# A fused attention and mixture-of-experts layer: one scaling, the gate matrix and the first turned tiles moved

## The diff under test

Tile 0 is scaled before the statistics of piece 2 on VectorE. Two constant matmuls are issued ahead of the wait for W1; the one in the wait for exp is gone, and the matmul that turns the gate matrix stands in its place, into another bank. Its two copies on VectorE move in front of the reciprocal of the denominator. The denominator's matmuls and carried(0) come before inside(1). The first two xf tiles are each signalled, turned into a bank of their own and cast by themselves; tiles 2 and 3 stay together. VectorE's low parts follow the same three pieces.

```diff
--- before.py
+++ after.py
@@ -29,7 +29,7 @@
 
 
 XN_ACT, XN_DVE = (1, 5), (0, 2, 3, 4, 6, 7)
-WARM_START, WARM_WEIGHT, WARM_ATT, WARM_NORM = 12, 1, 2, 1
+WARM_START, WARM_HIDDEN, WARM_ATT, WARM_NORM = 12, 2, 2, 1
 
 XW_ACT = (2, 3)
 
@@ -157,9 +157,11 @@
         ps_hid = bank[4:8]
         ps_score = first_two[:].rearrange("p (t r) -> p t r", t=2 * TILES)
         ps_top = [bank[2], bank[4]]
-        ps_prefix, ps_sums, ps_den, ps_gwt = bank[3], bank[4], bank[5], bank[3]
+        ps_prefix, ps_sums, ps_den, ps_gwt = bank[3], bank[4], bank[5], bank[0]
         ps_num = [bank[6], bank[7], bank[2], bank[1]]
-        ps_xft = bank[5:7]
+
+        ps_xft = [bank[5][:, 0:P], bank[3][:, 0:P], bank[6][:, 0:PW]]
+        xft_cols = [slice(0, P), slice(P, PW), slice(PW, OWN)]
 
         ps_y = [bank[0], bank[2]]
         ps_shared = bank[4]
@@ -283,9 +285,9 @@
             nc.scalar.copy(select[:], select_f[:]).then_inc(s["select_set"], 1)
 
 
-            for p in range(2):
-                act.wait_ge(s["xft_ps"], p + 1)
-                nc.scalar.copy(xft_hi[:, piece(p)], ps_xft[p][:, 0:PW]).then_inc(s["xft_hi_set"], 1)
+            for q in range(3):
+                act.wait_ge(s["xft_ps"], q + 1)
+                nc.scalar.copy(xft_hi[:, xft_cols[q]], ps_xft[q]).then_inc(s["xft_hi_set"], 1)
             act.wait_ge(s["dn_in"], 16)
             nc.scalar.copy(dn_hi[:], dn[:]).then_inc(s["dn_hi_set"], 1)
 
@@ -428,9 +430,9 @@
             plus_eps1(0)
             spread1(1)
             plus_eps1(1)
-            spread1(2)
             shift(0)
             scaled(0)
+            spread1(2)
             plus_eps1(2)
             scaled(2)
             scaled(3)
@@ -503,6 +505,9 @@
             dve.wait_ge(s["prefix_set"], 1)
             nc.vector.tensor_scalar(prefix[:, 1:TILES], ps_sums[:, 0:3 * SUM_W:SUM_W], prefix[:, 0:1], None,
                                     ALU.add).then_inc(s["prefix_set"], 1)
+            dve.wait_ge(s["gwt_ps"], 1)
+            nc.vector.tensor_copy(gwt_hl[:, 0:E], ps_gwt[:, 0:E])
+            nc.vector.tensor_copy(gwt_unit[:], ps_gwt[:, 0:E]).then_inc(s["gwt_dve"], 1)
             dve.wait_ge(s["den_ps"], 1)
             nc.vector.reciprocal(inv_den[:], ps_den[:, 0:TILES]).then_inc(s["inv_den_set"], 1)
             dve.wait_ge(s["inv_den_set"], 1)
@@ -524,9 +529,8 @@
             def normalize2(p):
                 dve.wait_ge(s["rstd2_set"], p + 1)
                 for t in piece_tiles(p):
-                    last = nc.vector.tensor_scalar(xf[:, t, :], att[:, t, :], bn2[:, t, MEAN:MEAN + 1], rstd2[:, t:t + 1],
-                                                   ALU.subtract, ALU.mult)
-                last.then_inc(s["xf_set"], 1)
+                    nc.vector.tensor_scalar(xf[:, t, :], att[:, t, :], bn2[:, t, MEAN:MEAN + 1], rstd2[:, t:t + 1],
+                                            ALU.subtract, ALU.mult).then_inc(s["xf_set"], 1)
 
             attend(0)
             attend(1)
@@ -536,10 +540,10 @@
             attend(3)
             spread2(1)
             plus_eps2(1)
-            def input_low(p):
-
-                dve.wait_ge(s["xft_hi_set"], p + 1)
-                nc.vector.tensor_tensor(xft_lo[:, piece(p)], ps_xft[p][:, 0:PW], word(xft_hi[:, piece(p)]),
+            def input_low(q):
+
+                dve.wait_ge(s["xft_hi_set"], q + 1)
+                nc.vector.tensor_tensor(xft_lo[:, xft_cols[q]], ps_xft[q], word(xft_hi[:, xft_cols[q]]),
                                         ALU.subtract).then_inc(s["xft_lo_set"], 1)
 
             normalize2(0)
@@ -552,15 +556,11 @@
             nc.vector.tensor_scalar(norm2_floor[:], norm2[:], 4 * NORM_EPS ** 2, None,
                                     ALU.max).then_inc(s["norm2_set"], 1)
             normalize2(1)
-
-            dve.wait_ge(s["gwt_ps"], 1)
-            nc.vector.tensor_copy(gwt_hl[:, 0:E], ps_gwt[:, 0:E])
-            nc.vector.tensor_copy(gwt_unit[:], ps_gwt[:, 0:E]).then_inc(s["gwt_dve"], 1)
             dve.wait_ge(s["gwt_dve"], 1)
             nc.vector.tensor_tensor(gwt_hl[:, E:2 * E], gwt_unit[:], word(gwt_hl[:, 0:E]),
                                     ALU.subtract).then_inc(s["gwt_set"], 1)
-            input_low(0)
-            input_low(1)
+            for q in range(3):
+                input_low(q)
 
             def product(c):
                 dve.wait_ge(s["silu_set"], c + 1)
@@ -683,6 +683,7 @@
             pe.wait_ge(s["ident_set"], 1)
             turn_xn(0)
             turn_xn(1)
+            keep_warm(WARM_HIDDEN, 7)
             pe.wait_ge(s["w1_in"], 16)
             hidden(0)
             turn_xn(2)
@@ -709,7 +710,8 @@
             top(1)
             summed(2)
             summed(3).then_inc(s["prefix_ps"], 1)
-            keep_warm(WARM_WEIGHT, 5)
+            pe.wait_ge(s["gw_diag_set"], 1)
+            mm(ps_gwt[:, 0:E], gw[:], gw_diag[:], start=True, stop=True).then_inc(s["gwt_ps"], 1)
 
 
             pe.wait_ge(s["weight_set"], 2)
@@ -735,12 +737,12 @@
 
             pe.wait_ge(s["upto_set"], 1)
             inside(0)
-            inside(1)
             pe.wait_ge(s["ones_set"], 1)
             pe.wait_ge(s["before_set"], 1)
             mm(ps_den[:, 0:TILES], ones[:], before[:], start=True, stop=False)
             mm(ps_den[:, 0:TILES], upto[:], weight[:, TILES:2 * TILES], start=False, stop=True).then_inc(s["den_ps"], 1)
             carried(0)
+            inside(1)
             carried(1)
             inside(2)
             carried(2)
@@ -748,6 +750,9 @@
             carried(3)
 
 
+
+            pe.wait_ge(s["gwt_dve"], 1)
+
             def residual(p):
                 pe.wait_ge(s["att_set"], PIECE_TILES * (p + 1))
                 for t in piece_tiles(p):
@@ -756,20 +761,16 @@
 
             residual(0)
             keep_warm(WARM_ATT, 4)
-            pe.wait_ge(s["gw_diag_set"], 1)
-            mm(ps_gwt[:, 0:E], gw[:], gw_diag[:], start=True, stop=True).then_inc(s["gwt_ps"], 1)
             residual(1)
             keep_warm(WARM_NORM, 4)
 
-            def turn_xf(p):
-                pe.wait_ge(s["xf_set"], p + 1)
-                for t in piece_tiles(p):
-                    last = nc.tensor.transpose(ps_xft[p][:, tile(t - p * PIECE_TILES)], xf[:, t, :], ident[:])
-                last.then_inc(s["xft_ps"], 1)
+            def turn_xf(t, out_):
+                pe.wait_ge(s["xf_set"], t + 1)
+                return nc.tensor.transpose(out_, xf[:, t, :], ident[:])
 
 
             def logits(p):
-                pe.wait_ge(s["xft_lo_set"], p + 1)
+                pe.wait_ge(s["xft_lo_set"], p + 2)
                 for t in piece_tiles(p):
                     first = t * 2 * E
                     mm(ps_route[:, first:first + 2 * E], xft_hi[:, tile(t)], gwt_hl[:], start=True, stop=False)
@@ -790,13 +791,15 @@
                 return low_pass(out_, first, slice(0, OWN))
 
 
-            turn_xf(0)
+            turn_xf(0, ps_xft[0]).then_inc(s["xft_ps"], 1)
+            turn_xf(1, ps_xft[1]).then_inc(s["xft_ps"], 1)
             first_products = ((ps_shared, SHARED * CHUNK_W, "shared_ps"), (ps_gate[0], 0, "gate_ready"),
                               (ps_up[0], P, "up_ready"))
             pe.wait_ge(s["gu_lo_set"], 5)
-            pe.wait_ge(s["xft_hi_set"], 1)
+            pe.wait_ge(s["xft_hi_set"], 2)
             high_passes(ps_shared, SHARED * CHUNK_W, piece(0))
-            turn_xf(1)
+            turn_xf(2, ps_xft[2][:, 0:P])
+            turn_xf(3, ps_xft[2][:, P:PW]).then_inc(s["xft_ps"], 1)
             for out_, first, _done in first_products[1:]:
                 high_passes(out_, first, piece(0))
             pe.wait_ge(s["gwt_set"], 1)
```

## The program it belongs to

```python
# x: (4, 1024, 128); every core owns 512 tokens of one sequence
xn  = layernorm(x)
h   = tanh(xn @ W1.T + b1)
s   = h @ W2.T + b2
e   = exp(s - max(s))                      # over blocks in which the softmax runs
att = x + cumsum(e * xn) / cumsum(e)
xf  = layernorm(att)
logits = l2norm(xf) @ l2norm(gate_w).T     # 16 experts
scores = sigmoid(logits)                   # the best 8, divided by their sum -> combine
y   = silu(xf @ w_gate[e]) * (xf @ w_up[e]) @ w_down[e]      # each expert, H = 64
out = att + sum_e combine[e] * y[e] + shared expert(xf)
```

## Where the time went without the edit

| | before |
|---|---|
| time, median of 2 runs | 46.56 us (46.23 to 46.89) |
| the profiled execution's own time | 46.48 us |
| its span, slowest core (core 7) | 44.7 us |
| spans of the eight cores | 43.7 to 44.7 us |
| granted TensorE clock, cores | 0.996 to 1.000 |
| TensorE busy | 39.6 us, 89% |
| VectorE, ScalarE, GpSimd busy | 28.7, 23.3, 27.2 us |
| chain that ended last | PE 64%, DMA 23%, of which gu<-gate_up 17% |

### Profiler output for the unedited kernel

How to read it: one execution, slowest core, us unless ns; L and a number is a source line. 1 busy time by engine, 2 the same in 40 slices (tenths; PEclk the granted TensorE clock), 3 DMA queues, 4 the chain that set the end, 5 groups by cost and what they waited for, 6 DMA issues and landing times.

```text
span 44.7 us, 746 instructions; the slowest of 8 cores (43.7 to 44.7 us)
## 1 busy us (share of the span) xinstructions
PE 39.6 (89%) x232; PEld 31.4 (70%) x232; DVE 28.7 (64%) x105; ACT 23.3 (52%) x49; POOL 27.2 (61%) x36
## 2 busy tenths in 40 slices
PE   0999997999799999968999999999999999999600
PEld 0333464897585998729998788868887889899400
DVE  2107987912957759996349999899951976397300
ACT  0057227766315999632929479177903939324300
POOL 3920977440410696779800089999999999992000
PEclk9999999999999999999999999999999999999998
DMA  0099688898910000000000000000000000000042
GB/s 0 23 306 176 76 147 208 180 315 326 352 46 24 0 15 7 0 0 0 0 0 0 0 0 0 0 0 0 0 0 0 0 0 0 0 15 0 0 160 74
DMA packets 1667, 2.74 MB, mean 61 GB/s; under 512 B 336, under 2 KB 1248, under 8 KB 1664
## 3 DMA queue, kind: packets, MB, share of 16 engines
q1 hardware_dynamic: 1056, 2.29, 19.5%
q10 hardware_dynamic: 608, 0.40, 2.9%
HBM read 2.44 MB, written 0.26 MB: 60 GB/s over the span
## 4 chain that ended last, share of the span: by engine, by line
PE 64%; DMA 23%; DVE 3%; ACT 2%; issue 1%
DMA gu<-gate_up 17%; PE bank L782 10%; PE bank L786 9%; PE bank L783 9%; DMA xin<-x 6%; PE bank L856 5%; PE bank L830 4%; PE bank L852 4%; PE bank L853 4%; PE bank L754 2%; PE bank L733 2%; PE bank L728 2%; PE bank L718 2%; PE bank L703 2%; DVE bias_rows L465 1%; PE bank L650 1%
## 5 line engine op out<-in xcount | busy, mean ns | idle before, releaser
L389 POOL TENSOR_TENSOR h_lo<-hfull,h_hi 128x512 fp32r<-128x512 f32 x7 | 8.8, 1295 | 0.1
L354 POOL TENSOR_TENSOR gu_lo<-gu,gu_hi 128x256 fp32r<-128x256 f32 (+1 forms) x9 | 6.1, 702 | 4.5 <-DVE xw L485 2.4
L782 PE MATMUL bank<-xft_hi,gu_hi 128*128 128x512 f32 (+1 forms) x20 | 7.5, 377 | 0.6 <-ACT xft_hi L288 0.6
L650 PE MATMUL bank<-warm 128*128 128x512 bf16 x16 | 6.7, 568 | 1.2 <-DVE warm L395 1.2
L783 PE MATMUL bank<-xft_hi,gu_lo 128*128 128x512 f32 (+1 forms) x20 | 7.2, 362 | 0.0
L786 PE MATMUL bank<-xft_lo,gu_hi 128*128 128x512 f32 (+1 forms) x20 | 7.0, 365 | 0.0
L294 ACT ACTIVATE silu<-bank 128x512 f32<-128x512 f32 x8 | 4.8, 595 | 3.1 <-PE bank L786 3.0
L573 DVE TENSOR_TENSOR hfull<-prod,bank 128x512 f32<-128x512 f32 x7 | 4.7, 683 | 2.2 <-PE bank L830 2.2
L298 ACT CAST h_hi<-hfull 128x512 fp32r<-128x512 f32 x7 | 4.2, 618 | 2.0 <-DVE hfull L573 1.9
L377 POOL TENSOR_TENSOR dn_lo<-dn,dn_hi 128x640 fp32r<-128x640 f32 (+1 forms) x2 | 2.8, 1438 | 3.7 <-DVE comb_hl L613 3.7
L568 DVE TENSOR_TENSOR prod<-silu,bank 128x512 f32<-128x512 f32 x7 | 4.8, 685 | 0.1
(11 more groups left out here) (125 smaller groups left out, 85.4 us busy)
## 6 DMA issues: line engine op xcount, KB each, us to landing
gu<-gate_up SPq DMA_DIRECT2D x1, 576.0 KB, 9.3
dn<-down_w SPq DMA_DIRECT2D x1, 576.0 KB, 10.3
gu<-gate_up SPq DMA_DIRECT2D x1, 512.0 KB, 7.6
xin<-x ACTq DMA_DIRECT2D x2, 128.0 KB, 3.4
xin<-x SPq DMA_DIRECT2D x2, 128.0 KB, 2.9
select_f<-pair_select SPq DMA_DIRECT2D x1, 128.0 KB, 9.7
out_t<-result_t ACTq DMA_DIRECT2D x1, 128.0 KB, 1.8
out_t<-result_t SPq DMA_DIRECT2D x1, 128.0 KB, 1.7
```

Source lines behind the costliest of these rows:

```text
L354: nc.gpsimd.tensor_tensor(gu_lo[:, cols], gu[:, cols], word(gu_hi[:, cols]), ALU.subtract).then_inc(s["gu_lo_set"], 1)
L389: nc.gpsimd.tensor_tensor(h_lo[c][:], hfull[c][:], word(h_hi[c][:]), ALU.subtract).then_inc(s["h_lo_pool"], 1)
L650: mm(bank[free][:], warm[:], warm[:].unsqueeze(1).broadcast_to([P, TILES, P]), start=True, stop=True)
L782: mm(out_[:, tokens], gu_hi[:, cols], xft_hi[:, tokens], start=True, stop=False)
```

## Timing with the edit

The edit cost 1.6% of the run time.

The changed kernel takes 47.07 us in the median (46.73 to 47.74, 36 runs) against 46.73 us of the kernel before in the same comparison (35 runs). The ratio is 1.0157, 95% interval 1.0128 to 1.0186: slower by 1.6%, where 46.1 us was forecast. The profiled execution has a span of 45.5 us on core 4; the cores lie between 44.7 and 45.5 us (before: 43.7 to 44.7).

What follows compares the result with a forecast made beforehand. The prediction took the slowest core as bound by the gu transfer up to the scores, then by the chain behind exp. Savings of 0.15 + 0.33 = 0.48 us took 46.56 to 46.1 us, range 45.6 to 46.6.

Steps and rivals of the forecast that it cites:

- From the first expert product TensorE is almost without a gap, so a start that is earlier moves the end with it.: Expert products to the end: TensorE runs almost gapless, so the 0.48 us saved ahead was to reach the end.
- The part before the scores counts as zero, for the slowest core waits for gu.: Up to the scores: VectorE idles 0.71 us until gu's first half lands, so scaling and warm-up changes count zero.
- 0.15 us from computing the denominator sooner.: Behind exp: the reciprocal no longer waits 0.47 us behind inside(1); two small copies fill that wait, saving 0.15 us.
- 0.33 us from turning the first xf tiles one by one: First xf tile to first expert product: tile 0's transpose and cast overlap the second tile; 1.64 becomes about 1.30 us.
- The way to the other side: a front delayed by 0.3 us or more and casts that cost more than they gain, at 46.8 us.: Where gu lands early, scaling and extra matmuls delay the hidden layer; no own chance, slower by over 2% got 0.04.

## Review

### Why the prediction was wrong

The main cause of the slowdown lies behind the last instruction that computes: an instruction load that now falls on the last store. ScalarE's list became one instruction longer, since the first two xf tiles are cast one by one. With that, an 8 KB load of instructions that came about 1 us behind the end of the kernel (44.93 us on core 0, span 43.9) comes at 42.60 us, just when the last store runs (issued at 41.73). The store then lands in 2.5 to 3.2 us instead of 1.7 to 1.8, on all eight cores, and from its issue to the end of the span it takes 3.19 us in the median instead of 2.14. About a sixteenth of the store, 8,196 bytes, starts only as the load ends. Two runs show it without the rest of the change: one added activation of a single element on ScalarE makes the kernel before 3.0% slower (1.0221 to 1.0378), while one added memset on VectorE changes nothing (0.9985, 0.9928 to 1.0041). And with one instruction taken off ScalarE's list, by issuing the gate matrix's load from SyncE, the store lands in 1.7 to 1.8 us again, and the changed kernel takes 46.42 us against 47.10 of the kernel before on the same chip (0.9858, 0.9806 to 0.9911). Its stages give 0.14 us of that gain; most of the rest is that the kernel before had a later slowest core on that chip.

Point by point:

- **"From the first expert product TensorE is almost without a gap, so a start that is earlier moves the end with it."** This step failed, and with it the forecast of 46.1 us. It held to the last copy of the result: 21.88 us from the first product before, 21.87 after. But the end of the span is the landing of the last store. The sum had no term for that stretch and so took its 2.14 us as fixed; it became 3.19. The prediction gave a time within 2% a chance of 0.82, and the time stayed within 2%, but by a loss that was not in the sum: that is luck.
- **The part before the scores counts as zero, for the slowest core waits for gu.** This step failed for the time, if not for the core that it was read from. In the profiled execution before, that wait of 0.71 us was one core's of eight; on the other seven the front carries through, with 6.88 us from piece 3's statistics to the second exp before and after. There the order of the scaling costs 0.19 us. The prediction named the idle wait but put no price on it. VectorE's rows on core 0, before:

```profile
4.51 0.17 DVE L406 TENSOR_SCALAR var_eps<-bn 128x2 f32<-128x2 f32 x1
4.59 0.42 DVE L401 BATCH_NORM_STATS2 bn<-xin 128x6 f32<-128x256 f32 x1
5.04 0.16 DVE L411 SCALAR_TENSOR_TENSOR shift<-bn,rstd 128x2 f32<-128x2 f32 x1
5.12 0.34 DVE L424 TENSOR_SCALAR xn<-xin,bn,rstd 128x128 f32<-128x128 f32 x1
...
5.71 0.60 DVE L424 TENSOR_SCALAR xn<-xin,bn,rstd 128x128 f32<-128x128 f32 x2 [0.18 <-POOL rstd L343]
6.23 0.42 DVE L401 BATCH_NORM_STATS2 bn<-xin 128x6 f32<-128x256 f32 x1
```

and after:

```profile
4.58 0.17 DVE L408 TENSOR_SCALAR var_eps<-bn 128x2 f32<-128x2 f32 x1
5.11 0.16 DVE L413 SCALAR_TENSOR_TENSOR shift<-bn,rstd 128x2 f32<-128x2 f32 x1 [0.36 <-POOL rstd L345]
5.19 0.34 DVE L426 TENSOR_SCALAR xn<-xin,bn,rstd 128x128 f32<-128x128 f32 x1
5.44 0.43 DVE L403 BATCH_NORM_STATS2 bn<-xin 128x6 f32<-128x256 f32 x1
...
5.98 0.59 DVE L426 TENSOR_SCALAR xn<-xin,bn,rstd 128x128 f32<-128x128 f32 x2
6.49 0.42 DVE L403 BATCH_NORM_STATS2 bn<-xin 128x6 f32<-128x256 f32 x1
```

The first scaling starts 1.61 us behind the first statistics (starting at 3.51 and 3.58 us) in both: it waits for the first rstd, not for piece 2's statistics. These filled that wait before; now VectorE idles 0.36 us, and the later wait of 0.18 us is gone, so piece 3 starts about 0.19 us later. With the gate matrix's load issued from SyncE, undoing the order of the scaling took the kernel from 46.42 to 46.22 us; the intervals of the two overlap, so the 0.19 us rests on the rows. The two added warm-up matmuls show no cost: the 6.88 us from piece 3's statistics to the second exp, which hold them, are the same before and after.
- **0.15 us from computing the denominator sooner.** The mechanism was right, the size 0.11: the reciprocal comes 0.22 us sooner, but the pair of residual sums takes 0.71 us instead of 0.61, as the second waits for carried(1), which now stands behind inside(1), and the stretch to xf grows by 0.11.
- **0.33 us from turning the first xf tiles one by one** (its own terms, 1.64 less 1.30, give 0.34). Right in kind, 0.21 in size. The mis-sized term is what follows the two xf tiles (0.60 us, to 19.35): a transpose, a narrower cast and handovers, 0.70 us by the prediction. The second transpose ends 0.37 us behind the tiles, the second cast 0.31 us behind that, and the product starts 0.14 us behind the cast: 0.82 us. Half the columns do not halve a cast: the two take 0.52 us one behind the other on ScalarE, where one wide cast took 0.37.
- **The way to the other side: a front delayed by 0.3 us or more and casts that cost more than they gain, at 46.8 us.** The delay of the front was real, 0.19 us, and the casts by tile gained 0.21. The slowdown came from neither, so that this rival names the right side is luck.

So -0.14 us to the last copy and +1.05 us behind it, 0.91 us slower on the median core of the profiled executions; the time, that of the slowest core, went up by 1.6%, some 0.73 us. What makes up the difference of 0.18 us was not tried.

### What to carry to other kernels

Before an instruction is added to a list, look at where the instruction loads (the queues named instruction) fall in the profile, above all in the last microseconds. Here a split that saved 0.21 us on the chain cost 1.05 us by moving such a load onto the last store, and taking another instruction off that engine's list gave it back. And a reordering that lets an engine wait for a result with nothing to do needs the price of what used to fill the wait.

### What the runs showed of the hardware

- An 8 KB instruction load took 0.3 to 0.6 us in the middle of the kernel and 0.35 to 1.65 us beside the last store; the store's last packets, 8,196 bytes on every core, started as it ended. In all eight executions profiled, the four with 60 instructions of ScalarE in the trace have the load inside the span, the four with 59 behind it. In the trace ScalarE's list ends with a drain and a semaphore instruction at the end of the span. With 60 instructions the load started 1.03 to 1.59 us behind the end of the drain, with 59 it started 0.98 to 1.31 us behind the end of the span. This fits a load that starts when ScalarE has passed a fixed place in its list, one instruction earlier in the longer one; no run tried other lengths, or what sets that place.
- The Trainium skill, "Runtime: NRT & Kernel Launch", section "Instruction fetch mechanics", says that an engine's instructions are streamed in by its own DMA queue, in blocks of 16 KiB, and that crossing a block is "mostly hidden". The trace agrees for the load of q14 at 17 us, whose cost shows in no stretch of the table, and in the size for q8, whose two packets in the span hold 16 KB each. It differs in the size for q14, 8 KB, and at the end of the kernel, where the stretch behind the last store grew by 0.7 to 1.3 us (medians of the four executions with the load inside the span).
